# Six K/V tiles made in the second attention, a third ring of marks in the route, h kept turned, and one barrier fewer at a stage's end

### What does this kernel compute?

```
x = x + xattn0(layernorm(x), ctx, bias)        # layer 0
x = x + moe0(layernorm(x))                     # 14 experts, hidden 512, two of them per token
x = x + xattn1(layernorm(x), ctx, mask)        # layer 1: k = ctx @ Wk.T, v = ctx @ Wv.T
h = layernorm(x)
x = x + shared(h) + moe1(h)                    # a shared expert of hidden 1024, and 8 experts of which two per token
```

### Which lines change?

- `LATE` becomes 6: the route makes 10 tiles of K/V, layer 0's experts load six tiles of ctx, and attention 1 makes six. The first four (`LATE_FIRST`) are made ahead of its loop as before; there the two others are turned as well. These are projected inside the loop at tile 0, into the banks O and Y, which are free then, and copied out by DVE. SyncE stores them ahead of tile 3's keys.
- The route's ring of marks has three buffers, the third in room that is free, and the inversions stand behind tile 4 (two), 5 (two) and 6 (four).
- In attention 1 POOL writes h to a ring of three rows, `hrow`. PE turns it from there, and ScalarE writes the turned h to `c["Hn"][:, b]`, which keeps it for all tiles. The shared expert reads it there: its own transposes and copies go, tile 0's too. POOL waits, before it writes a row, for the turning and the store of the h three tiles back.
- `end_phase` clears nothing and passes no second barrier, but for the last; GpSimd clears the semaphores of a stage within the next.

```diff
-LATE = 4
+LATE = 6
+LATE_FIRST = 4
...
         def end_phase():
-            nc.clear_and_free_semaphores(phase_sems)
+            c["retired"] = list(phase_sems)
             phase_sems.clear()
-            nc.all_engine_barrier()
...
# attention1
-        hT = sb("hT", [P, DC, P])
+        hrow = [sb(f"hrow{i}", [P, D]) for i in range(3)]
...
-        hx, hid = y[0][:, 0].rearrange("p (c t) -> p c t", c=DC), U[:, 0:FC]
+        hx, hid = c["Hn"][:, 0].rearrange("p (c t) -> p c t", c=DC), U[:, 0:FC]
...
# SyncE
-                sp.dma_start(token_rows(c["hn"], b), c["Hn"][:, b]).then_inc(c["hn_stored"][1], 16)
+                sp.dma_start(token_rows(c["hn"], b), hrow[b % 3][:]).then_inc(c["hn_stored"][1][b % 3], 16)
...
-                if b == 1:
-                    for i in range(LATE):
+                if b in (1, 3):
+                    for i in range(LATE_FIRST) if b == 1 else range(LATE_FIRST, LATE):
                         sp.wait_ge(late_kv_ready, i + 1)
...
# GpSimd
-                pool.tensor_scalar(c["Hn"][:, b], c["X"][:, b], rs[:], nm[:], ALU.mult, ALU.add).then_inc(h_ready, 1)
+                if b >= 3:
+                    pool.wait_ge(hT_done, b - 2)
+                    pool.wait_ge(c["hn_stored"][1][b % 3], 16 * (b // 3))
+                pool.tensor_scalar(hrow[b % 3][:], c["X"][:, b], rs[:], nm[:], ALU.mult, ALU.add).then_inc(h_ready, 1)
...
+            nc.clear_and_free_semaphores(c["retired"])
             for b in range(-3, B + 1):
...
# TensorE
+            def late_bank(i):
+                return S[2 + i % 2] if i < LATE_FIRST else (O, Y)[i - LATE_FIRST]
...
-            for i in range(LATE):
-                project_late(i)
+            for i in range(LATE_FIRST):
+                project_late_k(i)
+                project_late_v(i)
                 if i + 2 < LATE:
                     turn_late(i + 2)
...
                 if has(b + 1):
                     bring(b + 1)
+                if b == 0:
+                    project_late_k(LATE_FIRST)
+                    project_late_v(LATE_FIRST)
...
                 if has(b + 1):
                     project_q(b + 1)
+                if b == 0:
+                    project_late_k(LATE_FIRST + 1)
                 if has(b):
                     turn_e(b, 1)
-                if b == B - 1:
-                    turn_shared()
+                if b == 0:
+                    project_late_v(LATE_FIRST + 1)
...
# ScalarE
             def h_out(b):
                 act.wait_ge(hT_done, b + 1)
-                if b >= 1:
-                    act.wait_ge(lg_done, b)
-                act.activation(hT[:].rearrange("p c t -> p (c t)"), IN[:, 0:D], ACT.Copy).then_inc(hT_ready, 1)
+                act.activation(c["Hn"][:, b], IN[:, 0:D], ACT.Copy).then_inc(hT_ready, 1)
...
# VectorE
-                if b == B - 1:
-                    dve.wait_ge(hx_done, 1)
-                    dve.tensor_copy(hx.rearrange("p c t -> p (c t)"), IN[:, D:2 * D]).then_inc(hx_ready, 1)
...
                 if has(b + 2):
                     stats_ahead(b + 2)
+                if b == 0:
+                    late_out(LATE_FIRST)
                 if has(b + 1):
                     minima(b + 1, 0)
                     minima(b + 1, 1)
+                if b == 0:
+                    late_out(LATE_FIRST + 1)
...
# route_and_project
-        r["is_place"] = [sb(f"is_place{i}", [P, CHUNK, P])[:] for i in two]
-        r["in_slot"] = [sb(f"in_slot{i}", [P, CHUNK, moe.slots])[:] for i in two]
+        r["is_place"] = [sb(f"is_place{i}", [P, CHUNK, P])[:] for i in two] + [
+            weights["rows"][:].rearrange("p i d -> p (i d)").rearrange("p (b t) -> p b t", b=CHUNK)]
+        r["in_slot"] = [sb(f"in_slot{i}", [P, CHUNK, moe.slots])[:] for i in two] + [
+            r["tmp"][:].rearrange("p b e -> p (b e)")[:, 0:CHUNK * moe.slots].rearrange("p (b s) -> p b s", b=CHUNK)]
...
-                if 5 <= b < 5 + len(place_chunks(r)) // 2:
-                    for n in (2 * (b - 5), 2 * (b - 5) + 1):
-                        invert_places(pe, r, n, T, place_ready, slot_ready, inverted)
+                for n in {4: (0, 1), 5: (2, 3), 6: (4, 5, 6, 7)}.get(b, ()):
+                    invert_places(pe, r, n, T, place_ready, slot_ready, inverted)
...
             route_counters(pool, r, iotas_ready)
+            nc.clear_and_free_semaphores(c["retired"])
             gather_first(pool, c, routing, moe, weights, made)
...
# shared_expert
-                pe.wait_ge(xT_ready, n + 1)
...
-                        last = pe.matmul(HB[f % 4][:, 0:P], w1[:, i, f * P:(f + 1) * P], xT[n % 2][:, i],
+                        last = pe.matmul(HB[f % 4][:, 0:P], w1[:, i, f * P:(f + 1) * P], c["Hn"][:, S0 + n, i * P:(i + 1) * P],
...
-            turn(0)
-            turn(1)
...
-                if n + 2 < N:
-                    turn(n + 2)
...
-            in_out(0)
-            in_out(1)
...
-                if n + 1 < N:
-                    in_out(n + 1)
```

More of the change, by code:

```diff
@@ L99, in build @@
         c["late_loaded"] = nc.alloc_semaphore("late_loaded")
-        c["hn_stored"] = [nc.alloc_semaphore(f"hn_stored{layer}") for layer in range(2)]
+        c["hn_stored"] = [[nc.alloc_semaphore(f"hn_stored{layer}_{i}") for i in range(n)] for layer, n in ((0, 1), (1, 3))]
         moe0 = Moe(0, 14, 512, a["L0_ffn_w1"], a["L0_ffn_w2"], a["L0_ffn_b2"], ACT.Gelu)
@@ L258, in store_h @@
                 sp.wait_ge(h_ready, b + 1)
-                sp.dma_start(token_rows(c["hn"], b), c["Hn"][:, b]).then_inc(c["hn_stored"][0], 16)
+                sp.dma_start(token_rows(c["hn"], b), c["Hn"][:, b]).then_inc(c["hn_stored"][0][0], 16)
             load_fs(0, 0)
@@ L1154, in turn_h @@
                 for i in range(DC):
-                    last = pe.transpose(IN[:, i * P:(i + 1) * P], c["Hn"][:, b, i * P:(i + 1) * P], c["ident"][:])
+                    last = pe.transpose(IN[:, i * P:(i + 1) * P], hrow[b % 3][:, i * P:(i + 1) * P], c["ident"][:])
                 last.then_inc(hT_done, 1)
[L1158 to L1162, removed]
             def up_shared(first, end):
                 if first == 0:
-                    pe.wait_ge(hx_ready, 1)
+                    pe.wait_ge(hT_ready, 1)
                     pe.wait_ge(shared["loaded"], 16 * 3)
@@ L1193, in logits @@
                 for i in range(DC):
-                    last = pe.matmul(Y[:, 0:E], hT[:, i], wr[:, i], start=(i == 0), stop=(i == DC - 1))
+                    last = pe.matmul(Y[:, 0:E], c["Hn"][:, b, i * P:(i + 1) * P], wr[:, i], start=(i == 0), stop=(i == DC - 1))
                 last.then_inc(lg_done, 1)
@@ L1345, in _, with late_out @@
         def _(dve):
+            def late_out(i):
+                dve.wait_ge(late_kv_done, i + 1)
+                dve.tensor_copy(late_kv[i], (O, Y)[i - LATE_FIRST][:]).then_inc(late_kv_ready, 1)
             def combine(b):
@@ L1743, in gather_first @@
     pool.wait_ge(made, 4)
-    pool.wait_ge(c["hn_stored"][moe.layer], 16 * B)
+    stored = c["hn_stored"][moe.layer]
+    for i, sem in enumerate(stored):
+        pool.wait_ge(sem, 16 * ((B + len(stored) - 1 - i) // len(stored)))
     for n in range(2):
@@ L1868, in shared_expert @@
         two = range(2)
-        xT = [sb(f"xT{i}", [P, DC, P]) for i in two]
         hid = [sb(f"hid{i}", [P, FC, P]) for i in two]
@@ L1877, in shared_expert @@
                         for k in (r["hot"][0], r["hot"][1], r["tmp"], r["over"])]
-        bank = [stack.enter_context(nc.psum_tensor(f"shared_bank{i}", [P, 512], F32)) for i in range(8)]
-        T, R, HB, Y = bank[0], bank[1], bank[2:6], bank[6:8]
+        bank = [stack.enter_context(nc.psum_tensor(f"shared_bank{i}", [P, 512], F32)) for i in range(7)]
+        R, HB, Y = bank[0], bank[1:5], bank[5:7]
         slots_of = R[:, 2 * B * moe.E:2 * B * moe.E + 2 * S]
@@ L1912, in _ @@
         def _(pe):
-            def turn(n):
-                if n >= 1:
-                    pe.wait_ge(xT_ready, n)
-                for i in range(DC):
-                    last = pe.transpose(T[:, i * P:(i + 1) * P], c["Hn"][:, S0 + n, i * P:(i + 1) * P], c["ident"][:])
-                last.then_inc(xT_done, 1)
             def up(n):
-                pe.wait_ge(xT_ready, n + 1)
                 for f in range(FC):
@@ L1955, in _ @@
         def _(act):
-            def in_out(n):
-                act.wait_ge(xT_done, n + 1)
-                if n >= 2:
-                    act.wait_ge(hid_done, FC * (n - 1))
-                act.activation(xT[n % 2][:].rearrange("p c t -> p (c t)"), T[:, 0:D], ACT.Copy).then_inc(xT_ready, 1)
             def tile(n):
```

34 lines of the change are left out of this document (22 added, 12 removed).

### What did one profiled run look like?

The page is one execution under the profiler, slowest core; times in us unless marked ns, Lnnn a source line. Parts: engine busy times, 40 slices in busy tenths (PEclk is TensorE's granted clock), DMA queues, the critical chain, the costliest instruction groups (busy, mean ns, idle before and its releaser), DMA issues. The chain is left out here.

```text
span 972.5 us, 25476 instructions
## 1 busy us (share of the span) xinstructions
PE 922.1 (95%) x7420; PEld 830.1 (85%) x7421; DVE 511.5 (53%) x2152; ACT 501.7 (52%) x1425; POOL 436.8 (45%) x570
## 2 busy tenths in 40 slices
PE   5999999798999999789999899998999999999996
PEld 4788888697999999668878799997999999999996
DVE  3988988563444344279999553321333333333331
ACT  3877778233434343289999553332434334334332
POOL 5778885103555554535664420001244434434433
PEclk9999999899999999889999999999999999999999
DMA  8776674742222222353321299001111111111110
GB/s 263 236 229 202 185 240 149 286 137 93 70 70 70 71 69 65 127 168 88 91 62 44 69 376 341 18 28 33 34 59 53 51 56 46 47 53 54 50 33 1
DMA packets 98569, 107.36 MB, mean 110 GB/s; under 512 B 9858, under 2 KB 83992, under 8 KB 98234
## 3 DMA queue, kind: packets, MB, share of 16 engines
q1 hardware_dynamic: 88160, 80.76, 25.7%
q0 software_dynamic: 9936, 25.32, 8.7%
q10 hardware_dynamic: 394, 0.31, 0.1%
HBM read 86.68 MB, written 21.50 MB: 111 GB/s over the span
## 5 line engine op out<-in xcount | busy, mean ns | idle before, releaser
L2104 PEld LDWEIGHTS experts_bank<-xT,wp 128*128 128x128 f32 x1968 | 235.6, 194 | 8.4 <-issue 4.3
L2104 PE MATMUL experts_bank<-xT,wp 128*128 128x128 f32 x1968 | 236.3, 277 | 3.8 <-issue 2.0
L2146 ACT ACTIVATE Hn<-experts_bank,vecT 128x128 f32<-128x128 f32 x312 | 114.5, 367 | 167.5 <-PE experts_bank L2104 146.3
L1737 POOL DMA_INDIRECT rows<-token_rows,src x84 | 82.6, 984 | 179.9 <-DVE dst L1732 108.1
L2114 PE MATMUL experts_bank<-w,Hn 128*128 x624 | 142.6, 382 | 0.0
L2163 DVE COPY wp<-w 128x1024 f32 x123 | 90.4, 735 | 96.4 <-PE experts_bank L2104 95.5
L2114 PEld LDWEIGHTS experts_bank<-w,Hn 128*128 128x128 f32 x624 | 115.5, 190 | 15.8
L2146 ACT ACTIVATE hid<-experts_bank,vecT 128x128 f32<-128x128 f32 x180 | 66.0, 367 | 101.5 <-PE experts_bank L2104 92.0
L2114 PE MATMUL experts_bank<-w,hid 128*128 x360 | 85.0, 379 | 0.0
L2057 POOL DMA_INDIRECT out_dram<-yb,dst x39 | 41.2, 1056 | 90.2 <-DVE yb L2186 90.2
L1286 ACT ACTIVATE E<-U,mn 128x128 f32<-128x128 f32 x256 | 79.6, 392 | 2.2 <-DVE mn L1368 2.2
(11 more groups left out here) (286 smaller groups left out, 1569.6 us busy)
## 6 DMA issues: line engine op xcount, KB each, us to landing
w<-in_fside_Bx16xSxS_dram SPq DMA_DIRECT2D x32, 512.0 KB, 4.9
w<-in_L_ffn_w_dram SPq DMA_DIRECT2D x28, 512.0 KB, 6.4
w<-in_L_ffn_Wfc_dram SPq DMA_DIRECT2D x8, 1024.0 KB, 13.8
w<-in_L_ffn_Wproj_dram SPq DMA_DIRECT2D x8, 1024.0 KB, 12.7
token_rows<-Hn SPq DMA_DIRECT2D x32, 128.0 KB, 4.6
y<-token_outputs SPq DMA_DIRECT2D x16, 256.0 KB, 3.2
ctx<-in_ctx_dram SPq DMA_DIRECT2D x26, 128.0 KB, 4.5
keys_values<-WT SPq DMA_DIRECT2D x12, 256.0 KB, 2.0
```

The source lines that it names most:

```text
L1737: pool.indirect_dma_start(out=weights["rows"][:, n % 2], out_offset=None, in_=c["hn"], in_offset=bass.IndirectOffsetOnAxis(ap=routing["src ...
L2104: last = pe.matmul(HB[f % 4][:, 0:P], piece[:, i, (f % CF) * P:(f % CF + 1) * P], xT[par][:, i], start=(i == 0), stop=(i == DC - 1))
L2146: act.activation(hid[par][:, f], HB[f % 4][:, 0:P], moe.act, bias=bias).then_inc(hid_ready, 1)
```

### How long did it take before?

| | |
|---|---|
| median of three runs | 975.86 us (975.44 to 976.85) |
| the profiled execution | 974.42 us, span 972.5 us |
| PE busy | 922.1 us (95%) |
| DVE, ACT, POOL busy | 511.5, 501.7, 436.8 us |

### What was expected?

The prediction took TensorE to bound five of six stages, PE busy 922.1 of 972.5 us. It summed -3.4 - 4.0 + 0 - 2.8 - 0.4 + 2.1 = -8.5 us, giving 967.4 us from the median; range 964.0 to 971.4.

### Did it help?

The edit saved 1.0% of the run time.

The changed kernel takes 965.51 us (median of 8 runs, 964.53 to 972.0), the kernel before 976.58 us beside it on the same chip (8 runs): a ratio of 0.9898, 95% interval 0.9875 to 0.9921, or 10 us less (7.7 to 12.2); the two medians differ by 11.1 us.

The account below looks back on a forecast made before the run.

Parts of the forecast that it names:

- The forecast's case: Whole kernel: 8.5 us less, 967.4 us taken from the median; chance 0.50.
- Seams: Five of six stage ends: the second barrier goes and POOL clears semaphores in the next stage, saving 3.4 us.
- Route: Route stage: 10 context tiles instead of 12, PE-bound at 1.98 us a tile, saving 4.0 us.
- The ring of three: Route: third marks buffer and earlier inversions leave some 0.8 of 4.2 us of DVE's waits; second gather at about 214.1.
- the rival's loss: Route's end: gathers not brought forward, about 1 of the 4.0 us remains, -5.5 us in all, 970.4; chance 0.05.
- First tile of attention 1: Two K/V tiles hide in tile 0's waits, taken as 0; bounds a gain of 1.2 us, a loss of 4.0.
- h kept turned: Shared expert's loop: transposes of h go, 0.22 us of PE a pair, 13 pairs, saving 2.8 us.
- Its clock: Shared expert's start: low clock after PE idles about 4 us before the first GELU, costing 2.1 us, between 0 and 3.4.
- The end of attention 1: Last part of attention 1: one transpose pair (0.22 us) and a DVE copy (0.2 us) go, saving 0.4 us.
- The ring of h: Attention 1: POOL's two added waits before writing h have 9 us of slack and cost nothing.
- The slower rival: Attention 1: POOL waits for the store of h three tiles back, 1 us a tile, 4.5 us more, 980.4; chance 0.03.

Follow-up runs that it names:

- the two-buffer kernel: Changed kernel with two buffers of marks instead of three and inversions two behind each of tiles 5 to 8, still ten tiles: 968.8 us, ratio 0.9928 to the kernel before.
- the filled kernel: Changed kernel plus 17 useless matmuls in PE's wait for the shared expert's first GELU: 964.97 us, ratio 0.9876 to the kernel before.

### Why was the prediction right, point by point?

The forecast's case happened, and in the main by its steps. That the total came so near is in part luck: a gain that no step had (the tail) and a chance at the start of attention 1 stand against a clock that cost more than was put down.

1. **Seams**, -3.4: measured -3.8, and no wait for the moved clearing shows. The step lacked the tail: -1.4 us more at the very end, shown to go with the seams, its means open.
2. **Route**, -4.0: its stage became 4.40 us shorter, 0.52 of it the seam, so -3.9. The ring of three did what the prediction asked: 0.8 us of DVE's waits left, the second gather issued at 214.04 (it said 214.1), the first turn at 217.49 (it said 217.9, without the seam's 0.5), and the two-buffer kernel shows the rival's loss. What the step missed is another thing that is late next: ScalarE's last copy comes to wait for a store. It did in three of the six profiles with the early inversions and two such buffers, by 2.1 to 2.7 us. The spacing of the last tiles, which the expectation above gives as the reason, is not it: in the kernel before, the last copies start at 216.14, 218.11 and 219.87, as close as in the changed one (212.29, 214.27, 216.03). What differs is the landing: the store waited for took 4.0 to 4.7 us from its issue to the copy's start; the one behind it lands in 3.2 to 3.6 us in all six profiles, and in 2.1 to 2.5 in the four with twelve tiles. Why is not shown. The kernel before has such a wait too, 1.7 and 2.0 us in its two profiles, but at its sixth copy.
3. **First tile of attention 1**, 0: the profiled pair shows -0.5, and that much is luck. From the stage's start to the end of the second scores 23.6 us pass instead of 24.4; the next two tiles give 0.3 back. But 0.4 of it lies ahead of the first scores, where 5.2 us of low clock stand in the changed kernel and 6.8 in the one before. With equal low stretches there (the changed kernel against the one with seams and the kept h) the start is 0.5 us longer, as the step had it, and the term comes to a loss of about 0.4. From the first to the fourth tile's scores there are 23.1 us in each of seven profiles with the two tiles inside, 23.2 and 23.3 in the two of the kernel before, and 22.6 in the three that have the stop but only 3.4 us of low clock. The hiding thus rests on the clock, as the step had it: inside these tiles the two cost 0.5 us against an execution that loses little clock, and nothing against one that loses 6.8 us of it. Ahead of the loop they cost 2.8 to 4.15 us more than inside.

   A low stretch began in the stop of 2.00 us or up to 2.4 us behind it in all five profiles that have the stop, and there is none at that place in the seven that don't. The Trainium skill (TensorE: Matmul & The Clock Gate, "Why this matters for your kernels") names a longer idle than this as what drops the clock, and these traces don't agree with it.
4. **h kept turned**, -2.8: a tile of the loop takes 568.94 - 561.91 = 7.03 us instead of 7.25, times 13 that is -2.9. The stop of "about 4 us" is 3.97. Its clock was put at +2.1 in 0 to 3.4; the filled kernel shows 2.7 for this execution, and two other profiles 1.5 and 1.6. Here the term of the sum was undersized by 0.6 us, and it isn't one number. It is also counted against a kernel in whose two profiles the low stretch lies inside the wait: the kernel with the seams alone has the transposes, a low stretch of 6.8 us as in the changed kernel, and a stage 3.1 us longer. Against that one the kept h gives its 2.9 us and the clock costs nothing more.

   The end of attention 1 (-0.4): 0.3 of it came. The transposes and the copy went, but a wait of 0.2 us stands ahead of the same matmuls, now for DVE's minima:

```profile
PE attn_bank L1186 <- DVE mn L1388: 0.2, 1, 0.2
```

5. **The ring of h**, 0: POOL has no wait for `token_rows` in the changed kernel's profile. The slower rival had no footing.

The profiled pair without its seams: -3.9 in the route, -1.1 in attention 1 (-0.4 to the first scores, -0.1 to the fourth, -0.3 in the later tiles, -0.3 at the end), 0.0 in the shared expert (-2.9 + 2.7, and the first GELU 0.2 later). With -3.8 for the seams and -1.4 for the tail that is -10.2 us; the ratio gives -10.0. The spans of the pair differ by 8.9 us, mostly because attention 0 took 1.0 us longer outside of its seam.

### What carries over to other kernels?

A stage whose first dependent step hangs on another engine's queue should be looked at when PE's own work ahead of it is removed: here PE's wait for one GELU, which stood behind an exponential, grew from 1.21 to 3.97 us with a low clock behind it, and reordering two queues was worth 6.9 us of a stage, more than any part of the change. Moving PE work into a stop can also save the clock that is lost behind the stop: two tiles that gave 4.0 us where they left cost 1.0 us there, and 2.8 to 4.15 us more ahead of it. Before a stage's time is compared between two profiles, see where the low stretches lie in each: of two with the same instructions, the one with 1.6 us less of low clock behind the first turn was 1.3 us shorter here. When work is pulled forward, look again at the landing of each store that a buffer waits for.

### What did the runs show that was not expected?

- With the old seams POOL's last gather is issued 1.4 us later, in three profiles of three, with no wait that the profile shows.
- The cost of a low clock at one place varies: from 1.5 to 2.7 us at the shared expert's start in four profiles with the same stop of 3.97 us. Of two kernels that differ by 1 us in a seam, the times of six runs can't tell which is faster.
- Two function tables loaded with one exponential between them cost ScalarE 1.28 us each, with the next instruction 0.02 us behind the load. The Trainium skill (ScalarE: Activation LUTs, "What ACT_TABLE_LOAD costs") gives 1283 ns for the load, which agrees, and a drain of about 1.4 us for each switch, which these rows don't show.
